# Chunks 3 and 7 of an attention block run every matmul on 64 rows, as side-by-side pairs

## The edit

In chunks 3 and 7 no matmul uses all 128 rows any more. A projection group is cut into an upper half (rows 0 to 63, eight matmuls) and a lower half (rows 64 to 127, eight more, added to the same bank). A "row" of the new order holds one matmul of the upper half of one group and one of the lower half of the group before it, which is in the other bank. PV is cut in the same way: one side runs head 0 on rows 0 to 63 next to head 1 on rows 64 to 127, the other side the two remaining halves, in a later turn; when the side changes, TensorE waits for its own PV before. The order is laid unit by unit, and the first PV of a new pair of heads comes after that turn's scores and rows. In chunk 7 the PV results of both heads no longer share one bank with a second bank as a double buffer; each head has its own bank, as in the other chunks. The other six chunks keep their matmuls. The number of multiplications is unchanged.

```diff
+EMPTYING = 900.0
...
+HALVES = (3, 7)
...
+def o_place(su, hp):
     g, q0, nq = SUBS[su]
-    return (4 * (g % 4) + q0) * nq + nq * (nq + 1) // 2
-def o_place(su, hp):
-    nq = SUBS[su][2]
-    if nq == 4:
+    if nq == 4 or g in HALVES:
         return 2048, 512, False
     return 2048 + ((su * 8 + hp) % 2) * 512, nq * 65, True
...
+    def row(self, more=True):
+        if self.at_row == 0 and more and self.upper is None:
+            if self.forced is not None:
+                self.main.remove(self.forced)
+                group, self.forced = self.forced, None
+            else:
+                group = self.take()
+            if group is not None:
+                n = 0 if self.lower is None or self.lower[1] else 1
+                if self.lower is None:
+                    n = min((0, 1), key=lambda k: self.bank_time[k])
+                self.bank_before[group] = self.bank_free[n]
+                self.upper = (group, n)
+        if self.upper is None and self.lower is None:
+            return 0.0
+        self.pe.append(("row", self.upper, self.lower, self.at_row))
+        self.now += 220.0
+        self.at_row += 1
+        if self.at_row == 8:
+            if self.lower is not None:
+                group, n = self.lower
+                self.filled(group, n)
+                self.bank_free[n] = group
+                self.bank_time[n] = self.now
+            self.upper, self.lower, self.at_row = None, self.upper, 0
+        self.spend(0.0)
+        return 220.0
+    def bank_rests(self):
+        if self.at_row or self.lower is None:
+            return False
+        return self.now < self.bank_time[1 - self.lower[1]] + EMPTYING
+    def rows(self, budget):
+        self.debt += budget
+        while self.debt > 110.0 and not self.bank_rests():
+            ns = self.row()
+            if ns == 0.0:
+                self.debt = 0.0
+                break
+            self.debt -= ns
+    def drain(self):
+        while self.upper is not None or self.lower is not None:
+            self.row(more=False)
...
+        if self.halves:
+            if group in self.main:
+                self.main.remove(group)
+                self.main.insert(0, group)
+                self.forced = group
+            while self.forced is not None or any(
+                    c is not None and c[0] == group
+                    for c in (self.upper, self.lower)):
+                self.row()
+            return
...
+    def pv_parts(self, u):
+        if u not in self.pv_todo:
+            self.pv_todo[u] = [(m, side) for m in (0, 1) if pv_blocks(u)[m]
+                               for side in (0, 1)]
+        return self.pv_todo[u]
...
+    def pv_item(self, u, masked, side):
         su, hp, kd = UNITS[u]
+        g = SUBS[su][0]
+        todo = self.pv_parts(u)
+        for one in ((0, 1) if side is None else (side,)):
+            todo.remove((masked, one))
+        first = (su, hp) not in self.pv_done
+        self.pv_done.setdefault((su, hp), u)
         blocks = pv_blocks(u)[masked]
-        if not blocks:
-            return
-        g = SUBS[su][0]
-        n0 = self.pv_done.get((su, hp), 0)
-        total = pv_total(su)
-        self.pv_done[su, hp] = n0 + len(blocks)
         for k, _, _ in blocks:
             self.force(("v", (g // 4) * 4 + k // 4, k % 4, hp // 4))
-        self.pe.append(("pv", u, masked, n0, last))
-        left = total - self.pv_done[su, hp]
+        left = self.pv_left(su, hp)
+        self.pe.append(("pv", u, masked, side, first, not todo, left == 0))
         if left == 0:
             self.hold = 0.0
             self.o_out(su, hp)
-        elif left <= 4:
+        elif left <= 8:
             self.hold = self.now + 2000.0
-        self.spend(60.0 * len(blocks))
+        self.spend((60.0 if side is None else 34.0) * len(blocks))
...
+    def pv_side(self, u):
+        self.side = 1 - self.side
+        some = [(w, m) for w in range(max(0, u - 8), u - 1)
+                for m, side in self.pv_parts(w)
+                if side == self.side and w + m <= u - 2
+                and (not self.begins(w) or self.ended(w))]
+        for w, m in some:
+            self.pv_item(w, m, self.side)
+    def begins(self, u):
+        return UNITS[u][:2] not in self.pv_done
+    def ended(self, u):
+        i = UNITS[u][0] * 8 + UNITS[u][1]
+        return i == 0 or not self.pv_left((i - 1) // 8, (i - 1) % 8)
...
+    def halves_of(self, g, pairs):
+        while self.open is not None:
+            self.step()
+        self.halves, self.side = True, 0
+        units = [u for p in pairs for u in (2 * p, 2 * p + 1)]
+        for k, u in enumerate(units):
+            first = u >= 3 and self.begins(u - 3)
+            second = u >= 4 and UNITS[u - 4][:2] != UNITS[u - 5][:2]
+            if not (first or second):
+                self.pv_side(u)
+            self.scores(u)
+            if second:
+                self.pv_side(u)
+            ns = self.left() / (len(units) - k)
+            if g == NCH - 1:
+                ns = min(ns, 1200.0)
+            if len(units) - k > 4:
+                self.rows(ns)
+            else:
+                self.debt = 0.0
+                for _ in range(4):
+                    self.row(more=False)
+            if first:
+                self.pv_side(u)
+        self.drain()
+        self.halves = False
+        for u in range(units[-1] - 4, units[-1] - 1):
+            self.pv_rest(u)
+    def pv_rest(self, u):
+        for m, side in list(self.pv_parts(u)):
+            self.pv_item(u, m, side)
...
+            if g in HALVES:
+                self.halves_of(g, pairs[g])
+                continue
...
+                return eng.matmul(bank_of(bank), LHS[p0:p1, l0:l0 + 128],
+                                  RHS[p0:p1, r0:r0 + 512], start=start,
+                                  stop=stop, skip_group_check=True)
...
+            sides, upper_at = [None], {}
+            def row(upper, lower, kk):
+                if upper is not None:
+                    if kk == 0:
+                        wait_group(upper[0])
+                    mm = product(*upper, kk, 0, 64, kk == 0, False)
+                    if kk == 7:
+                        mm.then_inc(upper_sem, 1)
+                    if kk == 7:
+                        upper_at[upper[0]] = len(upper_at) + 1
+                if lower is not None:
+                    if kk == 0:
+                        t.wait_ge(upper_sem, upper_at[lower[0]])
+                    mm = product(*lower, kk, 64, 128, False, kk == 7)
+                    if kk == 7:
+                        mm.then_inc(fill_sem, 1)
...
+            def pv(u, masked, side, first, last, final):
                 su, hp, kd = UNITS[u]
                 g = SUBS[su][0]
                 b = g // 4
                 blocks = pv_blocks(u)[masked]
                 i = su * 8 + hp
-                if n0 == 0 and i:
+                o_at, o_head, one = o_place(su, hp)
+                k = pv_at[u, masked, side]
+                if side is not None and side != sides[0]:
+                    t.wait_ge(pv_sem, k - 1)
+                sides[0] = side
+                if first and i:
                     back = 1
-                    if SUBS[su][2] < 4 and SUBS[(i - 2) // 8][2] < 4:
+                    if one and o_place((i - 2) // 8, (i - 2) % 8)[2]:
...
-                    for s_ in range(2):
+                    pair = {None: ((0, 0, 128), (1, 0, 128)),
+                            0: ((0, 0, 64), (1, 64, 128)),
+                            1: ((1, 0, 64), (0, 64, 128))}[side]
+                    for s_, r0, r1 in pair:
                         o0 = o_at + s_ * o_head + q * 65
                         p0 = (u % 4) * 1024 + s_ * 512 + c0
                         v0 = (k * 16 + hp * 2 + s_) * VS
+                        end = final and j == len(blocks) - 1
                         mm = eng.matmul(
-                            ps[:, o0:o0 + 65], PT[:, p0:p0 + 128],
-                            VX[:, v0:v0 + 65],
-                            start=(n0 + j == 0 and not (one and s_)),
-                            stop=(n0 + j == total - 1
-                                  and not (one and not s_)),
+                            ps[:, o0:o0 + 65], PT[r0:r1, p0:p0 + 128],
+                            VX[r0:r1, v0:v0 + 65],
+                            start=(first and j == 0 and not (one and s_)),
+                            stop=(end and not (one and not s_)),
                             skip_group_check=True)
```

More of the change, by code:

```diff
@@ L68 @@
 UNITS = units_of()
+OF_PAIR = {}
+for _u, (_su, _hp, _) in enumerate(UNITS):
+    OF_PAIR.setdefault((_su, _hp), []).append(_u)
 def score_blocks(u):
@@ L116, in pv_blocks @@
     return [(kd, q, q * 128) for q in range(4)], []
-def pv_total(su):
+def o_place(su, hp):
     g, q0, nq = SUBS[su]
-    return (4 * (g % 4) + q0) * nq + nq * (nq + 1) // 2
-def o_place(su, hp):
-    nq = SUBS[su][2]
-    if nq == 4:
+    if nq == 4 or g in HALVES:
```

(133 more changed lines are left out.)

## The program it belongs to

```python
h = 16                                         # heads of 64; x is (16, 2048, 1024)
Q, K, V = heads(x @ WQ.T), heads(x @ WK.T), heads(x @ WV.T)
scores = einsum('bhqd,bhkd->bhqk', Q, K) / sqrt(64)
scores = where(tril(ones((2048, 2048))), scores, -1e9)
attn = softmax(scores)
out = einsum('bhqk,bhkd->bhqd', attn, V) -> (16, 2048, 1024)
x = layernorm(x + out @ WO.T)
xn = x * rsqrt(mean(x * x) + 1e-6)
scale = 127 / max(absmax(xn), 1e-5)
xq = clip(round(xn * scale), -128, 127) / scale
y = layernorm(x + (xq @ (w_int8 * weight_scale).T + bias))
```

## Baseline

| what | value |
|---|---|
| time, median of 3 | 974.26 us (973.99 to 975.16) |
| profiled execution | 973.92 us, span 972.4 us on the slowest core |
| spans of the 8 cores | 969.8 to 972.4 us |
| granted TensorE clock | 0.996 to 0.998 |
| PE busy | 919.7 us (95%), 8713 matmuls |
| ACT busy | 677.5 us (70%) |
| DVE busy | 534.5 us (55%) |
| POOL busy | 225.1 us (23%) |
| chain that ended last | PE 78%, DVE 5%, DMA 5%, ACT 4%, issue 3% |

### Profiler output for the unedited kernel

The page is one execution under the profiler, slowest core; times in us unless marked ns, Lnnn a source line. Parts: engine busy times, 40 slices in busy tenths (PEclk is TensorE's granted clock), DMA queues, the critical chain, the costliest instruction groups (busy, mean ns, idle before and its releaser), DMA issues.

```text
span 972.4 us, 23999 instructions; the slowest of 8 cores (969.8 to 972.4 us)
## 1 busy us (share of the span) xinstructions
PE 919.7 (95%) x8713; PEld 418.9 (43%) x8713; DVE 534.5 (55%) x1292; ACT 677.5 (70%) x701; POOL 225.1 (23%) x297
## 2 busy tenths in 40 slices
PE   2999999999999989999999999999999999999986
PEld 1444444444444434333444444444444444445542
DVE  0111188636884247653138737863587525777884
ACT  0146666777777699899744566676787779988951
POOL 5024322321212121211122322232121211122220
PEclk9999999999999999999999999999999999999998
DMA  9999441420143041221144241142323210123221
GB/s 120 151 181 208 56 66 34 132 75 12 30 112 94 15 55 44 72 61 50 36 63 66 77 142 23 34 135 72 50 34 104 66 50 12 33 50 101 85 59 67
DMA packets 99698, 71.28 MB, mean 73 GB/s; under 512 B 70656, under 2 KB 89088, under 8 KB 99584
## 3 DMA queue, kind: packets, MB, share of 16 engines
q1 hardware_dynamic: 78768, 50.88, 20.3%
q0 software_dynamic: 20816, 18.88, 14.6%
HBM read 55.05 MB, written 16.78 MB: 74 GB/s over the span
## 4 chain that ended last, share of the span: by engine, by line
PE 78%; DVE 5%; DMA 5%; ACT 4%; issue 3%; DVEq 2%; POOL 1%; POOLq 0%; SPq 0%; ACTq 0%
PE ps L817 47%; PE ps L871 16%; PE ps L837 15%; DMA WV<-wvt 4%; ACT PT L927 4%; DVE OS L996 2%; DMA QT<-QB 1%; DVEq L1056 1%; DVE SM L1057 1%; DVE SM L992 0%; DVE Z L968 0%; DVE Z L976 0%; DVE SM L1066 0%; POOL WK L1119 0%; POOL WQ L1119 0%
## 5 line engine op out<-in xcount | busy, mean ns | idle before, releaser
L927 ACT ACTIVATE PT<-ps,SM 128x1024 bf16<-128x1024 f32 (+2 forms) x576 | 588.7, 1065 | 153.8 <-PE ps L837 151.7
L1166 POOL TENSOR_TENSOR PT<-PT,MASK 128x256 bf16<-128x256 bf16 (+1 forms) x192 | 159.1, 836 | 495.5 <-ACT PT L927 495.3
L871 PE MATMUL ps<-VX,PT 128*128 128x65 bf16 x4352 | 233.3, 194 | 11.6 <-DVE OS L996 10.9
L871 PEld LDWEIGHTS ps<-VX,PT 128*128 128x128 bf16 x4352 | 178.1, 97 | 153.1 <-issue 110.1
L837 PE MATMUL ps<-QO,KT 64*128 64x512 bf16 (+2 forms) x1744 | 191.8, 300 | 7.6 <-ACT PT L927 5.8
L817 PE MATMUL ps<-XT,WK 128*128 128x512 bf16 x512 | 128.8, 382 | 17.3 <-DMA XT<-xt 17.3
L817 PE MATMUL ps<-W,QT 128*128 128x512 bf16 x512 | 135.7, 382 | 4.8 <-DMA QT<-QB 3.8
L817 PE MATMUL ps<-WO,QO 128*128 128x512 bf16 x512 | 135.5, 378 | 3.5 <-issue 2.5
L837 PEld LDWEIGHTS ps<-QO,KT 64*128 64x128 bf16 x1744 | 59.2, 94 | 181.9 <-issue 176.9
L817 PE MATMUL ps<-XT,WQ 128*128 128x512 bf16 x512 | 129.8, 380 | 0.0
L817 PE MATMUL ps<-WV,XT 128*128 128x512 bf16 x512 | 126.0, 378 | 0.9 <-DMA WV<-wvt 0.9
(11 more groups left out here) (55 smaller groups left out, 584.3 us busy)
## 6 DMA issues: line engine op xcount, KB each, us to landing
Z<-x SPq DMA_DIRECT2D x32, 512.0 KB, 4.2
y<-Z SPq DMA_DIRECT2D x31, 512.0 KB, 2.7
XT<-xt POOLq DMA_DIRECT2D x7, 1024.0 KB, 11.7
WK<-wkt POOLq DMA_DIRECT2D x4, 512.0 KB, 20.8
WQ<-wqt POOLq DMA_DIRECT2D x4, 512.0 KB, 24.1
WV<-wvt POOLq DMA_DIRECT2D x2, 1024.0 KB, 40.7
WO<-wot POOLq DMA_DIRECT2D x1, 2048.0 KB, 68.8
W<-w8t POOLq DMA_DIRECT2D x1, 2048.0 KB, 81.7
```

The costliest lines, as they stand in the source:

```text
L871: mm = eng.matmul(ps[:, o0:o0 + 65], PT[:, p0:p0 + 128], VX[:, v0:v0 + 65], start=(n0 + j == 0 and not (one and s_)), stop=(n0 + j == tota ...
L927: eng.activation(dst, src, AF.Exp, bias=EB, scale=0.125).then_inc(exp_sem, 1)
L1166: eng.tensor_tensor(blk, blk, msk, ALU.mult).then_inc(mask_sem, 1)
```

## Forecast, written ahead of the run

TensorE was taken to bound chunks 3 and 7, with ScalarE's exp close behind. Removing the steps between 64 and 128 rows was to save 13 us in chunk 3 and 8 in chunk 7, sum 21 us: 953 us, range 943 to 966.

## Measured

Change in run time: +1.4%.

The kernel became slower. The changed kernel took 987.38 and 988.51 us, the one before 973.99 to 975.38 us: the ratio is 1.0137, with a 95% interval of 1.0119 to 1.0154. The profiled execution took 988.51 us, span 987.0 us. The forecast was 953 us.

What follows compares the result with a forecast made beforehand.

Steps and rivals of the forecast that it cites:

- That TensorE bounds chunks 3 and 7 with ScalarE behind it: Chunks 3 and 7: TensorE sets the time, 1.10 us a unit, and ScalarE's exp stands close behind.
- 1.024 us an exp: ScalarE, chunk 3: exps need 11.26 / 11 us each, so a pair of heads can't go under 14.9 us.
- The saving of 0.2 us a unit: Chunks 3 and 7: removing both steps between 64 and 128 rows saves 24 us of TensorE time in each chunk.
- 27 to 53: PV halves side by side: a pair of 65 columns costs 27 to 53 ns, so PV is 3.1 to 6.1 us.
- A pair of heads then takes about 15.5 us: Chunk 3: a pair of heads falls from 17.09 us to about 15.5, 1.6 us x 8 = 13 us saved.
- TensorE's 12.3 to 15.3 us: TensorE's new sum for a pair of heads: scores 3.1, projections 6.1, PV 3.1 to 6.1 us.
- Chunk 7, forecast 8 us shorter: Chunk 7: same 120 units, but no second buffer for short heads and an unchanged tail, so 8 us saved.
- The rival that I named: 64-row PV or projection halves don't overlap: 5.6 us more a pair of heads, 16 times, about 1064 us; slower given 0.08.

## Afterwards

### Why the prediction was wrong

**The main cause.** The 64-row pairs do save the steps between 64 and 128 rows, but a side-by-side pair of accumulating groups holds both projection banks at once, so neither can be emptied while the other is filled. The kernel's planner therefore pauses after every eight rows until 900 ns have passed. The projection work then comes in bunches (0, 4 to 6, 2, 2 rows a turn instead of 2 each; a turn is one unit of attention), and TensorE and ScalarE, which share two score buffers, stop each other in turn. That order run with ordinary 128-row matmuls took 1000.1 us against 974.8, a price of 25 us; without its pause 982.0, so 18 of the 25 us go with the pause and the bunches. The pairs earn about 12 us of it back (987.4 and 988.5). The pause can't simply be left out: without it the pairs took 1025.3 us, with 23.2 us of TensorE waiting for VectorE to empty a bank in chunk 3 alone (1.2 with it), where 128-row matmuls in the same even order took 982.0.

**That TensorE bounds chunks 3 and 7 with ScalarE behind it** was right for the kernel before. The forecast read 1.024 us an exp from eleven in a run; one of these was a half exp and half of the others came at TensorE's pace. Unhindered a full one takes 1.00 us, and the exp behind a half one started 0.80 us after it, so a pair of heads needs at most 14 x 1.00 + 0.80 = 14.8 us of ScalarE. The forecast had 14.9; its two errors cancel, which is luck.

**The saving of 0.2 us a unit** was right for the steps themselves and wrong as time gained. Where rows came evenly and nothing was waited for, a unit (scores, two projections, eight PV blocks) went from 1.10 to 0.89 us. Halves of PV overlap, with 30 ns a pair inside the forecast's 27 to 53. But over the whole of chunk 3 projections and scores gave 17 us and PV took as much back, mostly in stops of TensorE inside its lists of matmuls, 13 to 14 us of them in front of a matmul that waits for an exp.

**The failed step: "A pair of heads then takes about 15.5 us".** I took the greater of two sums, TensorE's 12.3 to 15.3 us and ScalarE's 14.9, as if both engines could always run, and put their waits for each other, and the pause, at nothing. What was measured is 17.0 us, at which neither is full. By stretches of TensorE's time, waits included (means in chunk 3), a pair of heads spent 6.5 us on projections, where the forecast had 6.1, 4.4 on scores (3.1) and 6.5 on PV (3.1 to 6.1). In the changed kernel TensorE idled 12.2 us for ScalarE in chunk 3 (1.4 before), and ScalarE 14.4 for TensorE (10.1 before). The rule by which the planner rests until a bank is empty stood in the diff, and I priced it at nothing. So did the rule by which TensorE waits for its own PV when the side changes; it cost 3 to 4 us in chunk 3, about 0.11 us some 30 times. No run shows that 15.5 us would be reached with even rows and free banks.

**Chunk 7, forecast 8 us shorter, was 11.7 us longer** (mean of the cores, 151.1 us against 139.4). With chunk 3 alone changed the kernel took 0.2% more than before and chunk 7 its old 139.4 us, so the loss is of chunk 7's own order. The pause and the bunches are again a large part: with 128-row matmuls chunk 7 fell from 153.9 to 146.9 us without them. With the pairs and at most three rows a turn it took 143.2 us instead of 151.1, but two groups less, about 3.5 us of work, were laid in it, and the part behind it grew by 3.4 us. One more part can be read from the trace. Chunk 7 begins without its last four Q groups, and a group asked for at the last moment needs 16 rows as two halves where it needed 8 matmuls. PE and ACT in the changed kernel:

```profile
851.41 0.38 PE L961 MATMUL ps<-WO,QO 64*128 64x512 bf16 x1
...
853.91 0.34 PE L1005 MATMUL ps<-QO,KT 64*128 64x256 bf16 x4 [2.03 <-DVE QO L1159]
```

```profile
854.41 4.00 ACT L1105 ACTIVATE PT<-ps,SM 128x768 bf16<-128x768 f32 x4 [3.07 <-PE ps L1048]
```

TensorE stood 2.03 us for the cast of that Q, ScalarE 3.07 us for its scores, and that pair of heads took 11.0 us instead of 7.9. It isn't shown what the short pairs of heads of chunk 7 owe to the loss of their second PV buffer: it wasn't tried by itself. The order with 128-row matmuls and no pause, which has both the late Q and the single buffer, still took 146.9 us for chunk 7, 7.5 more than before (5 to 6 more on the two cores that kept their clock).

**The rival that I named, that 64-row pairs of PV or projection halves don't overlap (1064 us),** did not happen: a projection pair took 0.22 us and a PV pair 30 ns, about what one matmul on 128 rows takes (0.22 us and 33 ns). I looked for the danger in TensorE's array, and it was in the banks. The Trainium skill has it: "TensorEngine Tiling (Array Packing)", Gotcha 1: PSUM Pressure, says that row tiles running at once write to different banks and cannot share one. The trace agrees in that each row writes two groups in two banks. What that costs when there are only two banks the times above show: 1025.3 us against 982.0 in the same even order.

**Open:** chunks 4 to 6 took 2.3 us more than before with the pairs (320.6 against 318.3) and 318.4 with 128-row matmuls in the same order; one wait for a transposed tile grew from 0.8 to 2.5 us there, the rest has no cause shown. A third projection bank, which would separate holding from emptying, wasn't tried: all eight banks are in use (four for scores, two for PV, two for projections).

### What to carry to other kernels

Before matmuls are run side by side, count the banks: here two groups that accumulated together held both, and the emptying, queue of the other engine included, came onto TensorE's path. How many banks would have been enough wasn't tried. When two engines feed each other through two buffers, the greater of their sums is only a lower bound; look at how the filler work falls turn by turn, not only at its total, for in the same order with the same 128-row matmuls chunk 3 took 151.6 us with bunches and 142.9 without. Measure a saving over the whole stretch, not in one good turn: 0.21 us a unit in the best turn was nothing over chunk 3. And an order that a new form of matmul demands should be priced first with the old matmuls in it; here that run alone showed 25 us.

### What the runs showed of the hardware that was not expected

Some cores lost clock where others, with the same program, did not. The same stretch around the start of chunk 3 in the changed kernel, core 6 and then core 5 (start and end, length, busy time of PE, PEld, DVE, ACT and POOL with counts, granted clock, DMA share, GB/s):

```profile
340.00:344.00 4.00, 2.65 (x66) 1.52 (x59) 1.55 (x3) 3.43 (x4) 1.95 (x3) 0.99 0.12 24
344.00:348.00 4.00, 3.40 (x62) 2.18 (x63) 0.00 (x0) 3.51 (x5) 1.41 (x2) 0.50 0.53 69
348.00:352.00 4.00, 3.99 (x45) 2.29 (x46) 0.00 (x0) 2.45 (x3) 0.00 (x0) 0.50 1.09 120
```

```profile
340.00:344.00 4.00, 2.47 (x62) 1.62 (x61) 0.90 (x2) 3.89 (x5) 2.83 (x4) 1.00 0.18 37
344.00:348.00 4.00, 3.09 (x73) 1.89 (x70) 0.00 (x0) 3.62 (x4) 0.53 (x1) 1.00 0.69 97
```

Core 6 went to half clock, 1.2 GHz, for about ten us; in the 4 us before it its TensorE had been busy for 2.65 us, and no wait there was longer than 0.7 us. Core 5, with 2.47 us and a longest wait of 0.7 us too, kept 2.4 GHz, and so did a core of the kernel before with 2.56. What decides it isn't shown. Chunk 3 took 141.7 us on core 6 and 138.8 to 140.6 on the six cores that lost no clock in it, so such a fall costs 1 to 3 us. Before the change two of the eight cores had a short one in chunk 3 and none in chunk 7; with the pairs and the pause of the planner at 0 every core had some in chunk 7. For the changed kernel it is a small part: in chunk 7 each core lost between 1.7 and 3.4 us of full clock, of the 11.7 us by which the chunk grew.
